# Who clears the split keys, and what GpSimd does before its first power

**Trace summary.** One profiled execution on the slowest core, in us unless ns is written; L12 is line 12 of the kernel. 1 busy time (PEld: TensorE's weight loads), 2 busy tenths in 40 slices (PEclk: granted clock), 3 DMA queues, 4 the chain that ended last, 5 costly groups with the idle time before them and its releaser, 6 DMA issues.

```text
span 684.9 us, 16371 instructions
## 1 busy us (share of the span) xinstructions
PE 642.9 (94%) x4646; PEld 594.5 (87%) x4646; DVE 476.9 (70%) x1489; ACT 397.7 (58%) x1231; POOL 422.7 (62%) x463
## 2 busy tenths in 40 slices
PE   3799999999999799999999999999999999999994
PEld 2788888888888688888888899999999999999993
DVE  3689889889988467778777675566666666566551
ACT  1667777777777344454444555666566666666551
POOL 6634553563563106777777674788777777777724
PEclk9799999999999899999999999999999999999998
DMA  3194223223222214555556449988888888888697
GB/s 119 57 319 120 72 79 105 72 79 105 71 72 84 71 58 150 170 170 166 169 171 184 141 106 209 190 145 146 138 135 139 135 136 137 137 138 137 109 205 103
DMA packets 76867, 89.88 MB, mean 131 GB/s; under 512 B 10888, under 2 KB 70920, under 8 KB 76296
## 3 DMA queue, kind: packets, MB, share of 16 engines
q0 software_dynamic: 25728, 34.42, 29.4%
q1 hardware_dynamic: 51080, 54.71, 28.1%
HBM read 45.62 MB, written 47.65 MB: 136 GB/s over the span
## 4 chain that ended last, share of the span: by engine, by line
PE 71%; DMA 10%; ACT 6%; DVE 5%; issue 4%; POOL 3%; SPq 0%; POOLq 0%; DVEq 0%; ACTq 0%
PE bank L1587 10%; PE bank L1487 6%; PE bank L1406 5%; PE bank L1407 5%; PE bank L1408 5%; PE bank L1578 5%; PE bank L1463 4%; DMA routed_sum<-scratch 4%; PE bank L1653 3%; PE bank L1623 3%; DMA out_x<-routed_sum 3%; PE bank L1501 3%; PE bank L1433 2%; PE bank L1470 2%; PE bank L1458 2%
## 5 line engine op out<-in xcount | busy, mean ns | idle before, releaser
L770 POOL DMA_INDIRECT routed_sum<-scratch x75 | 116.7, 1555 | 35.7 <-ACT scratch L959 14.0
L722 POOL DMA_INDIRECT routed_rows<-scratch,slots x96 | 95.5, 995 | 28.8 <-issue 28.8
L1240 DVE SCALAR_TENSOR_TENSOR scratch<-scratch,bank 128x176 f32<-128x176 f32 x112 | 44.6, 398 | 85.5 <-ACT scratch L935 85.5
L935 ACT ACTIVATE scratch<-bank 128x176 f32<-128x176 f32 x144 | 45.9, 319 | 91.6 <-PE bank L1408 90.4
L1406 PE MATMUL bank<-wu_hi,xT_hi 128*128 (+1 forms) x288 | 93.8, 326 | 0.0
L1407 PE MATMUL bank<-wu_lo,xT_hi 128*128 (+1 forms) x288 | 93.1, 323 | 0.0
L1408 PE MATMUL bank<-wu_hi,xT_lo 128*128 (+1 forms) x288 | 92.8, 322 | 0.0
L844 ACT ACTIVATE scratch<-bank,nmax 128x128 f32<-128x128 f32 x256 | 72.0, 390 | 18.1 <-DVE nmax L1085 17.8
L1587 PE MATMUL bank<-ident,scratch 128*128 128x128 f32 x576 | 73.4, 283 | 2.3 <-DVE scratch L1177 2.3
L1587 PEld LDWEIGHTS bank<-ident,scratch 128*128 128x128 f32 x576 | 68.4, 195 | 3.1 <-issue 2.5
L1487 PEld LDWEIGHTS bank<-scratch 128*128 128x128 f32 x512 | 65.1, 196 | 2.0 <-issue 1.2
(11 more groups left out here) (197 smaller groups left out, 1751.6 us busy)
## 6 DMA issues: line engine op xcount, KB each, us to landing
scratch<-routed_rows SPq DMA_DIRECT2D x112, 136.5 KB, 2.6
scratch<-in_w_up SPq DMA_DIRECT2D x16, 396.0 KB, 3.3
scratch<-in_w_dn SPq DMA_DIRECT2D x16, 288.0 KB, 3.8
routed_sum<-pad_row SPq DMA_DIRECT2D x2, 2176.0 KB, 12.4
scratch<-in_x SPq DMA_DIRECT2D x32, 128.0 KB, 2.1
out_x<-routed_sum POOLq DMA_DIRECT2D x8, 512.0 KB, 9.6
scratch<-in_ctx_t SPq DMA_DIRECT2D x16, 192.0 KB
routed_rows<-pad_row SPq DMA_DIRECT2D x17, 136.5 KB, 3.0
```

The costliest lines, as they stand in the source:

```text
L722: g.indirect_dma_start(xs, bass.IndirectOffsetOnAxis(ap=slots[:, t.r * 8 + k:t.r * 8 + k + 1], axis=0), rows[t.r], None).then_inc(x_scatte ...
L770: g.indirect_dma_start(targets[b % ARRAYS], bass.IndirectOffsetOnAxis(ap=ids, axis=0), y_out[u.x % Y_BUFS], None, compute_op=ALU.add).then ...
```

**Old kernel.**

- time, median of 3 runs: 685.67 us
- profiled execution: time / span: 686.62 us / 684.9 us
- busy: TensorE / VectorE / GpSimd / ScalarE: 94% / 70% / 62% / 58%
- chain that ended last: TensorE / DMA / ScalarE / VectorE / GpSimd: 71% / 10% / 6% / 5% / 3%
- first instruction of GpSimd's list, of the SyncE queue, of ScalarE: 0.80, 0.81, 0.81 us
- GpSimd clears `pad_row`: from 1.59, 0.32 us
- GpSimd's first add and power of x (lines 608, 610): from 3.62, 0.19 us; from 3.89, 0.56 us
- GpSimd clears `ident_b`, `causal`: from 4.42, 0.19 us; from 4.56, 0.51 us
- GpSimd selects in `ident_b`: from 6.79, 0.32 us
- TensorE's first transposes: from 7.12, 0.66 us
- DMA of `w_lat`: issued, median time to landing: 1.25 us, 2.1 us

**Reference program.**

```python
def _L0_attn_ref(x, W_dq, W_uq, q_ln_g, q_ln_b, W_dkv, W_ukv, kv_ln_g, kv_ln_b, W_o):
    cq = _layernorm(x @ W_dq, q_ln_g, q_ln_b)
    Q = cq @ W_uq
    ckv = _layernorm(x @ W_dkv, kv_ln_g, kv_ln_b)
    KV = ckv @ W_ukv
    ...
    scores = jnp.einsum('bhqd,bhkd->bhqk', q, k) / math.sqrt(float(dh))
    scores = jnp.where(causal, scores, -jnp.inf)
    attn = jax.nn.softmax(scores, axis=-1)
    ...
    return o @ W_o.T

x = x + _L0_attn_ref(_layernorm(x, axis=-1), ...)              # 16 heads of 16
x = x + _L0_xattn_ref(ctx, ctx, _layernorm(x, axis=-1), ...)   # long convolution with 16 kernels
x = x + _L0_ffn_ref(_layernorm(x, axis=-1), ...)               # top 6 of 16 experts, and a shared one
```

**Modification.** VectorE's list now begins with the clear of `keys_split`. GpSimd no longer makes that clear; it makes the bf16 identity and the mask ahead of its first power, and clears the pad row behind the power of batch 1. ScalarE waits for both clears that `keys_zeroed` counts.

```diff
@@ GpSimd
             g.memset(g_exp[:, E:], -1.0).then_inc(blanks_made, 1)
-            g.memset(pad_row[:, :], 0.0).then_inc(zeros_made, 1)
             g.memset(vals[:, :, DH:DH + 1], 1.0).then_inc(blanks_made, 1)
-            rstd_x(0)
             g.memset(ident_b[:, :], 0.0).then_inc(blanks_made, 1)
             g.memset(causal[:, :], 0.0).then_inc(blanks_made, 1)
-            g.memset(keys_split[:, :].bitcast(F32), 0.0).then_inc(keys_zeroed, 1)
             pool.wait_ge(blanks_made, 7)
             g.affine_select(out=ident_b[:, :], in_=ident_b[:, :], compare_op=ALU.not_equal, fill=1.0, base=0,
                             pattern=[[-1, P]], channel_multiplier=1).then_inc(consts_made, 1)
@@
                             fill=MASKED, base=0, pattern=[[0, 4], [-1, P]],
                             channel_multiplier=1).then_inc(consts_made, 1)
+            rstd_x(0)
             rstd_lat(0)
             g.memset(queries_lo[:, :, :].bitcast(F32), 0.0).then_inc(keys_zeroed, 1)
             rstd_x(1)
+            g.memset(pad_row[:, :], 0.0).then_inc(zeros_made, 1)
@@ ScalarE
             take_latT(0)
-            act.wait_ge(keys_zeroed, 1)
+            act.wait_ge(keys_zeroed, 2)
             round_qk(0)
@@ VectorE
+            v.memset(keys_split[:, :].bitcast(F32), 0.0).then_inc(keys_zeroed, 1)
             x_statistics(0)
             norm_x(0)
             lat_statistics(0)
```

**Outcome.** New time over old: 0.9966, so close to no change.

The changed kernel takes 683.18 us, the median of 22 runs (680.59 to 685.44). The kernel before takes 685.58 us on the same chips (22 runs, 683.06 to 688.79). The ratio is 0.9966, with a 95% interval of 0.9951 to 0.9981, that is 2.3 us less (1.3 to 3.4). The profiled execution after took 683.7 us with a span of 682.0 us. It is one execution of a kernel whose runs lie 5 us apart, so the difference of the two spans, 2.9 us, says less than the rows.

What follows compares the result with a forecast made beforehand. Bound taken: one chain across engines, VectorE statistics, GpSimd power, VectorE normalisation, TensorE's first transposes. Saving 2.07 us less 0.1 for the clear leaves 1.9 us, giving 683.8 us, range 682.0 to 685.6.

Steps and rivals of the forecast that it cites:

- the hold: VectorE's first normalisation, 2.48 us against 0.41 for the second batch's, was read as held back while GpSimd works behind its power.
- The saving: At VectorE's first normalisation: with GpSimd emptied behind its power it should take about 0.41 us, 2.07 us less.
- The price at the head: Head of VectorE's list: a clear of about 2.2 us from 0.8 ends near 3.0, 0.1 us later than x.
- The rival: VectorE's clear held until GpSimd's list ends near 3.5, statistics 2.8 us later, kernel 686.4 us; slower by over 0.2%: 0.08.
- The way to the end: From the first transposes through the batches' chain of PE, ScalarE and VectorE, the lead of 1.9 us should pass to the end.
- The clock: TensorE's clock, granted at 0.50 from 28 to 35 us, may fall at other moments and eat or add to the lead.

**Why the prediction was right.**

**The cause.** The change removes an overlap. In the kernel before, VectorE's first normalisation of x (128x256, float32, from SBUF to SBUF) was issued 0.07 us after GpSimd had begun a run of three clears, and it took 2.48 us instead of 0.41. GpSimd's running clears held it. With every clear left on GpSimd, but begun only when the normalisation was done, it took 0.41 us and the kernel 1.6 us less (0.5 to 2.9). With a second clear of 2048 elements behind the first it took 4.23 us, with five 9.47: 1.75 us for each. The prediction read the hold from two rows, 2.48 and 0.41, and from the two ends that lay 0.15 us apart. That was right.

**How the profile named it.** The profile of before gives the select of the bf16 identity on GpSimd, which started at 6.79 us, as the last releaser of TensorE's first transposes, and puts no wait on VectorE: an instruction that is held counts as busy. The transposes wait for no bf16 identity in the code, and whether that select ended at 2.73 us, as in the changed kernel, or began only at 7.38, with GpSimd's work put behind the normalisation, they start about 0.15 us after the normalisation. Only the duration of one instruction beside its like, 2.48 to 0.41, showed the hold.

**The saving.** 2.07 us less were expected at the normalisation and 2.07 were found. This is the size of the hold and not of GpSimd's work: moving the split keys' clear alone left 0.74 us, so that clear carries 1.74 of it and the small clears of identity and mask 0.33.

**The price at the head.** The prediction charged 0.1 us for the clear at the head of VectorE's list. The statistics of x did start 0.09 us later, but their row was shorter, 0.37 instead of 0.43 us, and the normalisation started only 0.03 us later. That is why the transposes gained 2.04 of the 2.07 us. That 0.1 came so near was luck: it was made of two terms that were both mis-sized and cancelled. VectorE's list was taken to start at 0.8 us with the other engines; its first instruction starts at 1.30. The clear was put at 2.2 us by the slope of copies out of PSUM, 1.06 ns per element; it took 1.76 us, 0.86 per element. 0.8 plus 2.2 and 1.30 plus 1.76 both end near 3.0. By this sum, with the true start and the length of 2.2 us the clear would have ended at 3.5, and the sum would have been off by 0.5 us.

**The rival.** The prediction's way to a slower kernel, with 686.4 us, was that VectorE's clear is itself held by GpSimd's list. It did not happen: the clear ran in 1.76 us beside GpSimd's clears and selects from 1.31 to 3.33 us, and GpSimd's rows kept their lengths (mask's clear 0.52, its select 0.64). The Trainium skill, "SBUF — State Buffer", section "Who interferes with whom", says that an instruction of VectorE with at most one SBUF input outside the two-port modes does not contend with GpSimd; the trace agrees for this clear, and for the statistics, 0.43 us beside a select. It counts `tensor_scalar` among those that can enter a two-port mode and take the pair of ports that GpSimd uses; the held instruction is one, and 2.48 us against 0.41 agrees with that. A `tensor_scalar` that reads PSUM was not held: in the kernel before the two of the first batch's latents took 0.60 us beside a GpSimd clear of 0.52 us, and those of a later batch 0.59 us with GpSimd idle. What the two engines share, the rows show only by these lengths.

**The way to the end.** The prediction let its 1.9 us pass through the batches unshortened, and 2.3 (1.3 to 3.4) was measured. With four clears more the first transposes started 6.95 us later and the kernel took 7.0 us more (4.2 to 10.1). So most of a shift at the start arrives; that all of it does is the middle value of both measurements, and their intervals leave room for a loss of up to two fifths. The start is a chain in which each engine waits for the one before, and neither GpSimd's split of the weights nor the pad row's clear, now at 11.32 us, has taken over from it.

**The clock.** The prediction named TensorE's granted clock as what can add to the lead or eat it, and in single executions it did. From the first transposes to VectorE's first reciprocal, which ends the first batch's softmax, the same work took 29.6 us with the granted clock at 2.4 GHz throughout (the kernel with five clears, and that with the one clear moved), 30.7 in the changed kernel and 33.1 in the kernel before, where the clock was at 1.2 GHz for 10.2 us. So one profile of each would have credited the change with 4.4 us at that point. It is not shown that the change alters the clock: five other edits of the start gave 29.6 to 31.0 us in no order with their shift. Over whole executions the mean granted clock was 0.985 in the 22 runs of the changed kernel (0.981 to 0.989) and 0.986 in 29 runs of the kernel before that were taken with the experiments (0.982 to 0.990). The scatter of the times goes with it in part: the changed kernel took 684.3 and 685.2 us in the runs at 0.981 and 0.982, and 680.6 to 683.1 in those at 0.988 and 0.989. Whether the 0.3 us by which the time moved more than the transposes is clock or scatter is open; the interval holds 2.04.

**What to carry to other kernels.**

Compare an instruction with its like in another iteration: a VectorE instruction six times as long as its twin, with no wait shown, may be held, and GpSimd's rows that end just ahead of it say by what. Take the shortest of its kind for the twin, since most of them can be held too. At the head of this kernel such a hold cost about its whole length; it goes away by moving GpSimd's work off that moment, by reordering or by a wait, as much as by giving it to another engine. An engine that idles until its first data lands can take a clear almost free (0.03 us here), but count from the start of its own list, and judge such a change by many timed runs, since a pair of profiles can show twice the lead, as here 4.4 us for 2.04.

**What the runs showed that I had not expected.**

- The hold outlasts the instruction that was running. The normalisation was issued during the identity's clear (0.19 us), and stayed held through the mask's clear and that of the keys; with clears back to back it was held through up to seven of them and took 9.47 us. In every run it ended 0.14 to 0.16 us behind the shown end of the last clear of the run (6.97 to 6.82, 6.38 to 6.22, 8.72 to 8.56, 5.26 to 5.12), so with a length of 0.41 us it began, by an estimate from these rows, some 0.25 us ahead of that shown end. Where GpSimd stopped to wait for its own clears before the selects, it went ahead. The same page of the Trainium skill says that whoever issues first has the pair for the whole instruction; here the holder was a row of instructions, and the measurement decides.
- The same hold comes back in most later batches, before and after the change. Of the 16 normalisations of x in the changed kernel, four took 0.41 us and twelve 0.83 to 0.85, and each of those twelve began about 0.15 us behind the start of GpSimd's rounding of a part of the experts' weights. At the fifth that rounding still waited for its load, and the normalisation took 0.41 us; at the sixth it ran, and the normalisation took 0.84:

```profile
54.87 0.41 DVE L1023 TENSOR_SCALAR scratch<-scratch,mv,rstd 128x256 f32<-128x256 f32 x1
...
56.22 0.84 POOL L623 CAST wu_hi<-scratch 128x792 f32 x1 [1.38 <-DMA scratch<-in_w_dn]
...
66.41 0.84 POOL L623 CAST wu_hi<-scratch 128x792 f32 x1
66.56 0.84 DVE L1023 TENSOR_SCALAR scratch<-scratch,mv,rstd 128x256 f32<-128x256 f32 x1
```

  So a rounding holds it as a clear does. There TensorE did not wait for the normalisation in the profile, and no run asks what the hold costs in those batches.
- VectorE's first instruction starts at 1.30 us, 0.5 us behind the first of the kernel's own list on GpSimd, ScalarE and the SyncE queue, with nothing to wait for in the code.
- The granted clock at the same place of one and the same work differed between single executions: from none to 10.2 us at 1.2 GHz, worth up to 3.5 us.
